# K and the attention result moved in 2 KB rows, with copies of K and of the output regrouped among the engines

### Which function is being tuned?

```python
# x: (64, 128, 512), s: (64, 256); modulated_linear scales w per batch by a style of s and normalises its rows
kx = modulated_linear(x, s, k_aff_w, k_aff_b, k_w, k_b).reshape(B, N, 16, 32)
scores = jnp.einsum('bnhd,bnjd->bnhj', kx, kx) / math.sqrt(32)   # heads against heads of one token
A = jax.nn.softmax(scores, axis=-1)
out = jnp.einsum('bnhj,bnjd->bnhd', A, kx).reshape(B, N, 512)
x1 = x + modulated_linear(out, s, o_aff_w, o_aff_b, o_w, o_b)
# second layer: weight and bias generated from s, rank 30
U = (s @ W_dec + b_dec).reshape(B, 513, 30)
param = jnp.einsum('bik,kj->bij', U, V)
return x1 + jnp.einsum('bsd,bde->bse', x1, param[:, :-1]) + param[:, -1][:, None, :]
```

### What was edited?

- `kn` and `an` are laid out with the partition's group outermost, so that each of the DMAs that regroup K and the result moves 32 partitions with one row of 512 values (2 KB) where it moved four rows of 128. K's 16 DMAs of a round go 9 to SyncE's queue and 7 to GpSimd's (8 and 8 before).
- ScalarE copies K's tiles 2 and 3 ahead of the last part of `hi` for the output projection; TensorE takes that part last in tiles 0 to 2, and VectorE makes its `lo` behind the two turns.
- VectorE copies `kp` behind all four tiles of x1, where it did so between the second and the third.
- VectorE copies y out of PSUM, where ScalarE did.
- Two of the four diagonal DMAs go over GpSimd's queue.
- ScalarE makes x with bias of tiles 0 and 1 right behind their `hi`, ahead of VectorE's `lo`, which now waits for it there; the first row maxima stand behind the last `lo`.

```diff
-        kn_v = kn.rearrange("p (m q n) -> p m q n", m=KT, q=Q)
+        kn_v = kn.rearrange("p (q m n) -> p m q n", m=KT, q=Q)
...
+        def group(a, part, col):
+
+            return a[D * part:D * (part + 1), TOK * col:TOK * (col + 1)]
...
-                    for k in range(4 - GD):
-                        for q in range(Q):
-                            sp.dma_start(kq_s[D * q:D * (q + 1), :, k, :], kn_v[D * k:D * (k + 1), :, q, :])\
-                              .then_inc(k_moved, 16)
+                    for n in range(KS):
+                        k, q = n // Q, n % Q
+                        sp.dma_start(group(kq, q, k), group(kn, k, q)).then_inc(k_moved, 16)
...
+                if nxt:
+
+                    pool.wait_ge(pe_s, 4 * (t + 1))
+                    pool.wait_ge(dve_kp, t + 2)
+                    for q in range(2, Q):
+                        p = slice(32 * q, 32 * (q + 1))
+                        pool.dma_start(bds[p, q, :], kp[p, :, :, :].rearrange("p g c e -> p (g c e)"))\
+                            .then_inc(k_placed_pool, 16)
...
-                    for tiles in ((0, 1), (2,), (3,)):
-                        project(1, tiles, w_bank, pe_o, bank_free, part_ready)
+                    for i in range(3):
+                        o_part(0, i)
+                        o_part(1, i)
+                    for i in range(3):
+                        o_part(2, i)
+                    for m in range(3):
+                        o_part(m, 3)
+                    for i in range(KT):
+                        o_part(3, i)
...
                 def x_with_bias(i):
 
-                    act.wait_ge(dve_lo, 4 * (t + 1) + i + 1)
+                    if i >= 2:
+                        act.wait_ge(dve_lo, 4 * (t + 1) + i + 1)
...
-                        if i == 2:
-                            x_with_bias(0)
-                    for i in range(1, KT):
-                        x_with_bias(i)
+                        if i < 2:
+                            x_with_bias(i)
+                    x_with_bias(2)
+                    x_with_bias(3)
...
                 if prev:
-                    for i in range(KT):
+                    for i in range(3):
                         attended_hi(i)
                 if nxt:
                     k_out(2)
                     k_out(3)
+                if prev:
+                    attended_hi(3)
...
-                    for b in range(Q):
-                        act.wait_ge(pe_y, 4 * (t - 1) + b + 1)
-                        if later(t):
-                            act.wait_ge(stored[b], 16 * (t - 1))
-                        act.activation(yb_v[:, b, :], g_bank(b), ACT.Copy).then_inc(act_y, 1)
...
                 if prev:
-                    first_layer(0)
-                    first_layer(1)
-                if nxt:
...
+                    for m in range(KT):
+                        first_layer(m)
+                if nxt:
...
                     dve.tensor_copy(kp[:, :, :, :].rearrange("p g c (h n) -> p h (g c) n", n=2), kq_v).then_inc(dve_kp, 1)
-                if prev:
-                    first_layer(2)
-                    first_layer(3)
...
+                    for b in range(Q):
+                        dve.wait_ge(pe_y, 4 * (t - 1) + b + 1)
+                        if later(t):
+                            dve.wait_ge(stored[b], 16 * (t - 1))
+                        dve.tensor_copy(yb_v[:, b, :], g_bank(b)).then_inc(dve_y, 1)
```

More of the change, by code:

```diff
@@ L58, in cond_resid_kernel @@
     E = 2 * H
-    GD = 2
-    GA = 8
+    KS = 9
+    AS = 8
     DQ = 2
@@ L102, in cond_resid_kernel @@
         bd_probs = p_diag.rearrange("p (c g q e) -> p c g q e", c=Q, g=GG, q=Q)
-        kn_v = kn.rearrange("p (m q n) -> p m q n", m=KT, q=Q)
+        kn_v = kn.rearrange("p (q m n) -> p m q n", m=KT, q=Q)
         kq_v = kq.rearrange("p (h c n) -> p h c n", h=H, n=2)
-        kq_s = kq.rearrange("p (m k n) -> p m k n", m=KT, k=4)
         v_v = vt.rearrange("p (g q d) -> p g q d", g=GG, q=Q)
         aq_v = aq.rearrange("p (h c n) -> p h c n", h=H, n=2)
-        aq_s = aq.rearrange("p (m k n) -> p m k n", m=KT, k=4)
-        an_v = an.rearrange("p (m q n) -> p m q n", m=KT, q=Q)
+        an_v = an.rearrange("p (q m n) -> p m q n", m=KT, q=Q)
         yb_v = yb.rearrange("p (q f) -> p q f", q=Q)
@@ L203, in cond_resid_kernel @@
         k_moved, k_moved_pool = sem("k_moved"), sem("k_moved_pool")
-        k_placed = sem("k_placed")
+        k_placed, k_placed_pool = sem("k_placed"), sem("k_placed_pool")
         a_moved, a_moved_pool = sem("a_moved"), sem("a_moved_pool")
@@ L210, in cond_resid_kernel @@
         pe_hilo = sem("pe_hilo")
-        act_hi, act_xtb, act_k, act_v, act_exp, act_aq, act_ahi, act_z, act_y, act_bp = (
-            sem(n) for n in ("act_hi", "act_xtb", "act_k", "act_v", "act_exp", "act_aq", "act_ahi", "act_z", "act_y", "act_bp"))
+        act_hi, act_xtb, act_k, act_v, act_exp, act_aq, act_ahi, act_z, act_bp = (
+            sem(n) for n in ("act_hi", "act_xtb", "act_k", "act_v", "act_exp", "act_aq", "act_ahi", "act_z", "act_bp"))
         dve_sub, dve_rsum, dve_inv, dve_prob, dve_turned = (
             sem(n) for n in ("dve_sub", "dve_rsum", "dve_inv", "dve_prob", "dve_turned"))
-        dve_lo, dve_max, dve_bp, dve_bs, dve_alo, dve_x1, dve_kp = (
-            sem(n) for n in ("dve_lo", "dve_max", "dve_bp", "dve_bs", "dve_alo", "dve_x1", "dve_kp"))
+        dve_lo, dve_max, dve_bp, dve_bs, dve_alo, dve_x1, dve_kp, dve_y = (
+            sem(n) for n in ("dve_lo", "dve_max", "dve_bp", "dve_bs", "dve_alo", "dve_x1", "dve_kp", "dve_y"))
         def steps(eng, body):
@@ L298, in body @@
                     sp.wait_ge(dve_kp, t + 2)
-                    for q in range(Q):
+                    for q in range(2):
                         p = slice(32 * q, 32 * (q + 1))
@@ L308, in body @@
                         sp.wait_ge(dve_alo, 4 * t)
-                    for n in range(16 - GA):
+                    for n in range(AS):
                         k, q = n // Q, n % Q
-                        sp.dma_start(an_v[D * k:D * (k + 1), :, q, :], aq_s[D * q:D * (q + 1), :, k, :])\
-                          .then_inc(a_moved, 16)
+                        sp.dma_start(group(an, k, q), group(aq, q, k)).then_inc(a_moved, 16)
                     if prev:
@@ L318, in body @@
                     for b in range(Q):
-                        sp.wait_ge(act_y, 4 * (t - 1) + b + 1)
+                        sp.wait_ge(dve_y, 4 * (t - 1) + b + 1)
                         sp.dma_start(out[Q * (t - 1) + b], yb_v[:, b, :]).then_inc(stored[b], 16)
@@ L352, in _ @@
                 for q in range(Q):
-                    pool.dma_start(kq_s[D * q:D * (q + 1), :, k, :], kn_v[D * k:D * (k + 1), :, q, :])\
-                        .then_inc(k0_moved, 16)
+                    pool.dma_start(group(kq, q, k), group(kn, k, q)).then_inc(k0_moved, 16)
             pool.wait_ge(pe_u, 2 * CH)
@@ L363, in body @@
                     pool.wait_ge(dve_kp, t + 1)
[L364 to L367, removed]
+                    for n in range(KS, 16):
+                        k, q = n // Q, n % Q
+                        pool.dma_start(group(kq, q, k), group(kn, k, q)).then_inc(k_moved_pool, 16)
+                if nxt:
[5 more added lines that the diff above has]
+                            .then_inc(k_placed_pool, 16)
                 if cur:
@@ L373, in body @@
                         pool.wait_ge(dve_alo, 4 * t)
-                    for n in range(16 - GA, 16):
+                    for n in range(AS, 16):
                         k, q = n // Q, n % Q
-                        pool.dma_start(an_v[D * k:D * (k + 1), :, q, :], aq_s[D * q:D * (q + 1), :, k, :])\
-                            .then_inc(a_moved_pool, 16)
+                        pool.dma_start(group(an, k, q), group(aq, q, k)).then_inc(a_moved_pool, 16)
             steps(pool, body)
@@ L532, in body @@
                     if prev:
-                        pe.wait_ge(k_placed, 64 * t)
+                        pe.wait_ge(k_placed, 32 * t)
+                        pe.wait_ge(k_placed_pool, 32 * t)
                     else:
@@ L537, in body @@
                         if later(t):
-                            pe.wait_ge(act_y, 4 * (t - 2) + j + 1)
+                            pe.wait_ge(dve_y, 4 * (t - 2) + j + 1)
                         elif prev:
@@ L586, in part_ready, with o_part @@
                         pe.wait_ge(dve_alo, 4 * (t - 1) + i + 1)
-                    for tiles in ((0, 1), (2,), (3,)):
-                        project(1, tiles, w_bank, pe_o, bank_free, part_ready)
+                    def o_part(m, i):
+                        if m == 0:
+                            part_ready(i)
+                        if i == 0:
+                            bank_free(m)
+                        for n, (a, b) in enumerate(((w_hi, hi), (w_hi, lo), (w_lo, hi))):
```

(54 more changed lines are left out.)

### Where does the old version spend its time?

The page is one execution under the profiler, slowest core; times in us unless marked ns, Lnnn a source line. Parts: engine busy times, 40 slices in busy tenths (PEclk is TensorE's granted clock), DMA queues, the critical chain, the costliest instruction groups (busy, mean ns, idle before and its releaser), DMA issues.

```text
span 774.2 us, 19118 instructions
## 1 busy us (share of the span) xinstructions
PE 682.3 (88%) x7582; PEld 563.9 (73%) x7582; DVE 513.6 (66%) x1198; ACT 511.8 (66%) x1202; POOL 172.5 (22%) x286
## 2 busy tenths in 40 slices
PE   4999687599999998999996999989998999897766
PEld 4676366587878787887775787878787878786555
DVE  2153384585959595959594686868686869592942
ACT  4364154586959695959593777777777878682651
POOL 5104302222221313040404022222222222213020
PEclk9799878799999999999998999999999999998889
DMA  8967932618291829182825546383728282916241
GB/s 237 354 211 176 294 110 71 162 35 213 70 234 47 217 67 222 56 213 69 211 76 145 143 116 173 84 204 86 202 59 230 58 229 51 237 33 133 68 124 55
DMA packets 97385, 111.79 MB, mean 144 GB/s; under 512 B 14196, under 2 KB 71620, under 8 KB 95376
## 3 DMA queue, kind: packets, MB, share of 16 engines
q1 hardware_dynamic: 88528, 92.90, 43.3%
q0 software_dynamic: 8768, 17.66, 9.7%
HBM read 40.26 MB, written 20.97 MB: 79 GB/s over the span
## 4 chain that ended last, share of the span: by engine, by line
PE 44%; DVE 13%; ACT 13%; SPq 13%; DMA 12%; issue 4%; ACTq 0%; DVEq 0%
PE Wp L451 25%; SPq L288 9%; DVE lo L960 6%; ACT arena L761 5%; DMA arena<-arena 5%; DVE arena L1062 4%; PE Gp L618 4%; ACT hi L784 3%; DMA u_scratch<-arena 3%; DMA arena<-in_L_cond_W_dec_dram 2%; PE Wp L526 2%; DVE kp L1077 2%; PE Gp L545 2%; PE Wp L608 2%; SPq L267 2%
## 5 line engine op out<-in xcount | busy, mean ns | idle before, releaser
L451 PE MATMUL Wp<-hi,w_hi 128*128 128x512 f32 x496 | 197.2, 398 | 15.3 <-DVE lo L978 6.6
L451 PE MATMUL Wp<-lo,w_hi 128*128 128x512 f32 x496 | 195.4, 394 | 0.0
L451 PE MATMUL Wp<-hi,w_lo 128*128 128x512 f32 x496 | 195.4, 394 | 0.0
L366 POOL DMA_DIRECT2D arena<-arena x120 | 73.2, 618 | 378.8 <-ACT arena L761 373.1
L451 PEld LDWEIGHTS Wp<-hi,w_hi 128*128 128x128 f32 x496 | 94.7, 191 | 37.2 <-ACT hi L784 12.5
L960 DVE SCALAR_TENSOR_TENSOR lo<-Wp,par,hi 128x128 fp32r<-128x128 f32 x240 | 64.7, 342 | 73.8 <-ACT hi L740 73.8
L451 PEld LDWEIGHTS Wp<-hi,w_lo 128*128 128x128 f32 x496 | 94.5, 191 | 20.0
L451 PEld LDWEIGHTS Wp<-lo,w_hi 128*128 128x128 f32 x496 | 94.8, 191 | 19.5
L376 POOL DMA_DIRECT2D arena<-arena x128 | 69.6, 552 | 127.3 <-ACT arena L823 127.1
L761 ACT ACTIVATE arena<-Wp,bias,par 128x128 f32<-128x128 f32 x240 | 88.2, 457 | 13.8 <-PE Wp L451 13.6
L823 ACT ACTIVATE arena<-Gp 128x512 f32<-128x512 f32 x64 | 37.3, 599 | 78.4 <-PE Gp L599 44.4
(11 more groups left out here) (99 smaller groups left out, 896.4 us busy)
## 6 DMA issues: line engine op xcount, KB each, us to landing
arena<-arena POOLq DMA_DIRECT2D x264, 64.0 KB, 3.9
arena<-in_x_dram SPq DMA_DIRECT2D x16, 1024.0 KB, 6.6
out_dram<-arena SPq DMA_DIRECT2D x64, 256.0 KB, 3.5
arena<-arena SPq DMA_DIRECT2D x248, 64.0 KB, 2.7
arena<-in_L_cond_W_dec_dram SPq DMA_DIRECT2D x64, 240.0 KB, 6.5
arena<-kp SPq DMA_DIRECT2D x60, 256.0 KB, 5.2
u_scratch<-arena SPq DMA_DIRECT2D x4, 1024.0 KB, 9.0
ust<-u_scratch SPq DMA_DIRECT2D x16, 256.0 KB, 3.7
```

Source lines behind the costliest of these rows:

```text
L366: pool.dma_start(kq_s[D * q:D * (q + 1), :, k, :], kn_v[D * k:D * (k + 1), :, q, :])\
L451: last = pe.matmul(bank(m), a[w][:, i, m * P:(m + 1) * P], b[:, i, :], start=(i == 0 and n == 0), stop=(i == KT - 1 and n == 2))
```

### How long did it take before?

| | |
|---|---|
| time, median of 3 runs | 774.18 us (768.18 to 776.28) |
| profiled execution, its own time | 776.05 us |
| its span | 774.2 us |
| TensorE busy | 682.3 us (88%) |
| VectorE busy | 513.6 us (66%) |
| ScalarE busy | 511.8 us (66%) |
| GpSimd busy | 172.5 us (22%) |
| mean granted TensorE clock | 0.952 |

### What was predicted before the run?

TensorE was taken as the limit, idle only 30.3 us from 200 to 700 us, 2.4 us a round; about 1.5 us back in about 15 rounds gave 22 us, so 774 - 22 = 752 us, range 740 to 768.

### What happened to the run time?

Change in run time: -4.8%.

The changed kernel took 732.88 us (median of 4 runs, 730.97 to 741.47), the kernel before on the same chips 771.18 us (768.14 to 776.28). The ratio of their times is 0.9519, with a 95% interval from 0.9421 to 0.9616: faster by 38 us. The profiled execution has a span of 729.2 us; TensorE is busy for 664.7 us of it (91%), VectorE for 552.6 us (76%), ScalarE for 479.3 us (66%), and the mean granted clock is 0.973.

What follows compares the result with a forecast made beforehand.

Steps and rivals of the forecast that it cites:

- the sum: Rounds from the second on: of 2.4 us idle a round about 1.5 come back, 22 us in about 15 rounds; setup and drain unchanged.
- The first term: Generator's layer waiting for x1: with kp's copy behind x1, the 13.3 us of TensorE idle time should nearly all go.
- the 1.3 us: K's moves: start about 1.3 us sooner by the new ScalarE order, so kp should be copied no later than now.
- The second term: Scores, read as waiting for kp's four diagonal copies (12.6 us idle): two on each queue end about 1.7 us sooner.
- The third term: End of hi, lo and x with bias (4.4 us idle): on VectorE, y copies cost the chain perhaps half of 2.2 us.
- The strongest way to the other side: Scores: kp and GpSimd's diagonal copies land 2 us later, costing 30 us, about 790 us; slower by over 1% had chance 0.08.

### Why was the prediction right in direction and wrong in size?

The time fell by 38 us, from 771 to 733 us, where 22 us and 752 us had been forecast, with a lower bound of 740 us. The main cause of the gain is three parts of the change: ScalarE's earlier copy of K's last tiles, the diagonal fill over two queues, and y copied by VectorE. With only these three in place, and K's moves still split 9 to 7, the kernel took 736.9 us at a ratio of 0.950, as good as the whole change. Undone one at a time they cost 13, 21 and 18 us by the medians.

- **The step that failed is the sum, which left out the late rounds.** The prediction took 30.3 us of idle time over a window, 2.4 us a round, as all there was to win, counted 1.5 us back in each of 15 rounds, and left the drain as it was. The even rounds gave what it had forecast in all: 39.6 us before and 37.95 us after, 23 us in 14 rounds. But three of the 14 rounds of the kernel before took 41 to 46 us, at the same places in both of its profiles, and these cost 10 to 11 us above even ones; the drain gave 3.6 us more. The sum put both at nothing. In the longest round kp's copy stood still for 6.4 us for the last of K's moves, which landed beside the load of x, and the granted clock fell to half speed behind the idle time, so that products of 1.08 and 1.90 us took 1.93 and 3.00 us. The clock's share stands in no wait. The prediction's own rows showed the sign of it: a longest wait for x1 of 6.7 us where the mean was 1.1, and, in the rows of SyncE's queue, which are of this very round, 9.9 us from the last issue of K (411.21 us) to the first diagonal copy (421.10 us), where the even round behind it has 3.6 us.
- **The first term, the wait for x1, was credited to the wrong part.** The prediction said that with kp's copy behind x1 the wait of 13.3 us should nearly all go. That part alone made no gain (782.0 us, ratio 1.004, interval 0.999 to 1.009): the wait for x1 fell to nothing and the scores' wait grew from 11.1 to 31.4 us, since kp came to the diagonal later. Put back between the x1 tiles in the changed kernel it cost nothing (732.0 us). What takes the wait away without handing it on is the new order on ScalarE, by which K's moves begin 2.8 us behind the output projection's first product and not 4.1 us (449.54 to 453.65 us before), so that K is there before x1 needs VectorE. With the order undone as well as kp's place, the wait was 7.5 us and the time 751.3 us, so that the rest of the change took off some of it too; with the order undone alone, 745.6 us, in scores that waited 18 us. The prediction saw the 1.3 us, but used them only to argue that kp would be no later.
- **The second term, the fill, was right in kind.** Undone in the changed kernel it cost 21 us by the medians (753.5 us) and 13 us by the ratios to the kernel before (0.969 against 0.952), with the scores waiting 26.0 us; alone on the kernel before, where the wait for x1 still stood, it gained about 9 us. The prediction left the drain as it was; it shrank by 2 to 5 us, and how much of that is the fill's stays open. The last scores began 11.5 us behind the start of kp's copy before (701.60 to 713.11 us) and 7.8 us after (660.51 to 668.31 us), but they themselves waited 1.64 us before and 1.58 us after. Most of the difference lies ahead of them, in the z products, x1's transposes and y, which took 6.5 us before, behind a late round with the granted clock at 0.50, and 3.9 us after. The Trainium skill, in DMA: Bandwidth & Descriptors, section Specifications, gives GpSimd's path a first-byte latency of about 1 us and SyncE's about 0.6 us. From issue to landing the profile agrees in direction: a diagonal copy took 5.5 us from GpSimd's queue and 4.9 us from SyncE's, and the split paid all the same.
- **The third term, y on VectorE, was right in kind.** Undone it cost 18 us by the medians (751.3 us) and 10 us by the ratios, as V's transposes then waited 17.0 us for x with bias; alone on the kernel before it gained about 9 us. VectorE's 2.5 us of y copies a round stand outside the changed kernel's chain in the round shown, since VectorE waited for ScalarE there; with x with bias of tile 1 made later they stood in it.
- **The 2 KB rows changed nothing.** Alone 770.7 us (ratio 0.9965, interval 0.9923 to 1.0007), undone in the changed kernel 737.4 us with the same mean round of 38.0 us. The prediction gave them no term, and rightly. The Trainium skill, in Perfetto Trace Analysis, section DMA Optimizations, says of HBM bandwidth that DMAs under 2 KB carry a significant cost each and that batching them can help much. These moves stay inside SBUF, and no run here shows such a gain. With the rows alone changed they landed in 2.7 us (SyncE) and 4.0 us (GpSimd), against 2.7 and 3.9 us before; in the changed kernel rows of 2 KB took 2.6 and 3.4 us and rows of 512 B 2.5 and 2.4 us. The path also has about 1 us to spare: SyncE's last issue of K ended at 389.93 us, by the median landing it was there 2.6 us later, and x1 let go of VectorE at 393.52 us.
- **The strongest way to the other side** was kp landing late behind x1, at 790 us. That mechanism is real, as kp's place alone showed, and the order and the fill outrun it.

The account: the 14 rounds went from 565.0 and 567.7 us (two profiles) to 532.4 and 532.9 us, 33.7 us; the drain from 73.1 to 69.5 us on the mean, 3.6 us; together 37.3 us of the measured 38. Of the 33.7 us about 23 are even rounds (1.65 us times 14) and about 11 the late ones.

To which part the late rounds owe their end is not settled, but the traces narrow it. In the kernel before, GpSimd's queue paused for 2.64 us within K's moves in the first and the last of the three, and the one between follows at the lower clock. The kernels with kp's place alone and with y's copy alone have the same pauses, and 44.6 us in the round of the first. With y's copy and the fill together the queue paused within K's moves in the 13th round (1.6 us), and the late rounds are the 13th and the 14th. With the rows alone the queue began K's moves late in the round of 45.9 us, but not in that of 42.7 us. In the changed kernel the queue paused as well (3.64 us, once in the rounds and once in the drain), but ahead of the result's moves, and no round took more than 38.7 us in either of its profiles. With the short rows back the pause fell within K's moves again (2.42 us), and that round took 38.9 us. So two things may protect the changed kernel, the place of the pause and K's earlier start; no run had the pause within K's moves and the old order beside the rest of the change.

### What carries over to other kernels?

Before a mean idle time per round is taken as the bound, lay out every round: a few that are 2 to 6 us longer can hold nearly a third of the gain, as here, and a clock that falls behind an idle stretch adds to them without appearing as a wait. Here one copy stood between two waits: moving it behind the first only handed the time to the second, and making its input earlier took it out of both. So ask of each part of a change what its next consumer waits for. Parts that end at one point of a round should be tried alone and undone alone: here the fill was worth 9 us on the old kernel and 13 to 21 us in the new.

### What did the runs show of the hardware that was not expected?

GpSimd's queue paused between two issues for 2.64 us, at the same move of K (the second of its eight, in the seventh and the last of the 14 rounds), in both profiles of the kernel before and in those with only kp's copy moved or only y's copy moved. In the changed kernel a pause of 3.64 us fell ahead of the result's moves, where nothing waits for it:

```profile
399.91 0.50 POOL L382 DMA_DIRECT2D arena<-arena  x1 [3.64 <-issue]
```

The pauses of a run lie seven rounds apart, which are 112 DMAs of this queue before and 119 after, so that the place may follow from what the queue had issued; this was not tried. In the kernel before the pause (406.90 to 409.55 us) lies under VectorE's four copies of 32x1024 values (406.89 to 409.64 us). But in other rounds the same copies do not stop the queue, and VectorE copied nothing for most of the changed kernel's pause. What makes it stays open.

Behind 6.6 us without a matmul (416.5 to 423.1 us) the granted clock was 0.50 and was at full speed again only from 428 us. One run of the kernel before with the fill alone took 1715.92 us: TensorE was busy for 98% of it, at a granted clock of 1.00, and its products of 128x512 took 0.83 us where they took 0.40; nothing in the trace says why. And the setup differed by chance: the first copy of kp inside the rounds began between 126.5 and 136.6 us over the other profiles, 136.6 and 127.9 us in two of the same kernel.
